# Vision tower on one core: attention one slot sooner, routing split over three engines, injects and states in pairs

## The diff under test

- Attention: in a TensorE slot the scores go ahead of other work, the maxima, the turned scores and the values go one slot sooner, and VectorE does the maxima after the scan and the inject of the slot instead of before. The matmul that spreads B goes one slot sooner. The fillers are dealt out anew (31 in a round before, 32 after).
- Routing: VectorE keeps 12 of its 25 steps; GpSimd gets 10 small ones and ScalarE two more, in slots 15 to 21. The comparisons with the maximum use unnormalised exponentials and a steep ReLU.
- Injects: two slots are multiplied by one VectorE instruction of 128x1024. States: GpSimd writes two columns by one instruction every second slot.
- The first layer norm of chunk c+2 goes 8 or 9 slots later on three engines; its three parts on GpSimd move from slots 13, 18 and 21 to 22, 26 and 29. The softplus steps on GpSimd (SOFT) go from slots 12 to 19 to slots 12 and 15 to 21.
- A three-column copy into `xnT` goes from VectorE to ScalarE.

```diff
-AT = {"S": [9, 11, 13, 15], "max": [10 + _w for _w in range(NW)],
-      "T": [19, 20, 22, 23, 25, 26, 28, 29], "P": [21, 21, 24, 24, 27, 27, 30, 30]}
-FILLERS = {7: 4, 8: 5, 11: 5, 16: 1, 23: 6, 24: 1, 25: 1, 26: 5, 27: 2, 30: 1}
+AT = {"S": [9, 11, 13, 15], "max": [9 + _w for _w in range(NW)],
+      "T": [18, 19, 21, 22, 24, 25, 27, 28], "P": [20, 20, 23, 23, 26, 26, 29, 29]}
+FILLERS = {6: 2, 7: 4, 8: 5, 11: 5, 16: 1, 23: 6, 24: 1, 25: 3, 26: 3, 29: 2}
+SOFT = (12, 15, 16, 17, 18, 19, 20, 21)
...
             def attend_first(k, s):
...
-                if s == 18:
+                if s in AT["S"]:
+                    scores(k, 2 * AT["S"].index(s))
+                if s == 17:
                     use = A["top"]
...
             def attend(k, s):
...
-                if s in AT["S"]:
-                    scores(k, 2 * AT["S"].index(s))
...
-                    if has(c) and n == 14:
+                    if has(c) and n == 13:
                         spread_b(c, odd, 1)
-                    if has(c + 1) and n == 30:
+                    if has(c + 1) and n == 29:
                         spread_b(c + 1, 1 - odd, 0)
...
             def prepare(k, q, n):
+                if n == 1:
...
+                    act.activation(xnT[:, 0:3], xnT[:, CH:CH + 3], ACT.Copy, scale=col("keep", k, k + 1))\
+                       .then_inc(tail_kept.sem, 1)
...
+                if n == 16:
+                    act.wait_ge(route_pool.sem, route_pool.at(k, 1))
                     act.activation(rt[:, 2, :, :], rt[:, 1, :, :], ACT.Exp).then_inc(route_act.sem, 1)
+                    act.activation(rt[:, 3, :, :], rt[:, 1, :, :], ACT.Relu, scale=1e34, bias=1.0).then_inc(route_act.sem, 1)
+                if n == 19:
+                    act.wait_ge(route_pool.sem, route_pool.at(k, 5))
+                    act.activation(rt[:, 13, :, :], rt[:, 8, :, :], ACT.Relu, scale=1e38, bias=1.0).then_inc(route_act.sem, 1)
+                    act.wait_ge(route_dve.sem, route_dve.at(k, 7))
                     act.activation(st_f[:, 14, :], st_f[:, 13, :], ACT.Exp).then_inc(route_act.sem, 1)
...
             def feed(k, n):
                 h = n // NU
-                dve.wait_ge(xd_in[n % 8].sem, xd_in[n % 8].at(k, 16 * (n // 8) + 16))
+                for i in (n, n + 1):
+                    dve.wait_ge(xd_in[i % 8].sem, xd_in[i % 8].at(k, 16 * (i // 8) + 16))
                 if n % NU == 0:
                     dve.wait_ge(b_full.sem, b_full.at(k, h + 1))
-                dve.tensor_tensor(xd[:, n % 8, :], xd[:, n % 8, :], b_ps[:, :], ALU.mult).then_inc(injected.sem, 1)
+                pair = xd[:, n % 8:n % 8 + 2, :]
+                dve.tensor_tensor(pair, pair, b_ps[:, :].unsqueeze(1).to_broadcast([128, 2, BAND]), ALU.mult)\
+                   .then_inc(injected.sem, 1)
...
                 if n == 15:
...
                     dve.tensor_reduce(st[:, 10, :], rt[:, 0, :, :], X_AXIS, ALU.max).then_inc(done.sem, 1)
...
+                if n == 17:
+                    dve.wait_ge(route_pool.sem, route_pool.at(k, 2))
+                    dve.tensor_reduce(st[:, 16, :], rt[:, 4, :, :], X_AXIS, ALU.max).then_inc(done.sem, 1)
+                    dve.tensor_reduce(st[:, 11, :], rt[:, 2, :, :], X_AXIS, ALU.add).then_inc(done.sem, 1)
+                    dve.wait_ge(done.sem, done.at(k, 2))
+                    dve.tensor_tensor(rt[:, 5, :, :], rt[:, 4, :, :], wide_of(16), ALU.is_equal).then_inc(done.sem, 1)
                     dve.wait_ge(done.sem, done.at(k, 3))
...
                     dve.reciprocal(st[:, 12, :], st[:, 11, :]).then_inc(done.sem, 1)
...
+                if n == 18:
+                    dve.wait_ge(route_pool.sem, route_pool.at(k, 4))
+                    dve.tensor_reduce(st[:, 17, :], rt[:, 7, :, :], X_AXIS, ALU.max).then_inc(done.sem, 1)
                     dve.wait_ge(done.sem, done.at(k, 6))
...
+                    dve.scalar_tensor_tensor(out=st[:, 13, :], in0=st[:, 17, :], scalar=-1.0, in1=st[:, 12, :],
+                                             op0=ALU.add, op1=ALU.mult).then_inc(done.sem, 1)
+                if n == 20:
+                    dve.wait_ge(route_act.sem, route_act.at(k, 4))
+                    dve.tensor_scalar(st[:, 15, :], st[:, 14, :], 1.0, None, ALU.add).then_inc(done.sem, 1)
+                    dve.wait_ge(route_pool.sem, route_pool.at(k, 6))
+                    dve.tensor_reduce(st[:, 18, :], rt[:, 9, :, :], X_AXIS, ALU.max).then_inc(done.sem, 1)
...
+                    dve.reciprocal(st[:, 19, :], st[:, 15, :]).then_inc(done.sem, 1)
...
+                    dve.tensor_tensor(rt[:, 10, :, :], rt[:, 9, :, :], wide_of(18), ALU.is_equal).then_inc(done.sem, 1)
+                if n == 21:
+                    dve.wait_ge(route_pool.sem, route_pool.at(k, 9))
                     dve.tensor_copy(w_parts[:, :, 0, :], rt[:, 13, :, :]).then_inc(done.sem, 1)
...
+                    if has(c):
+                        scan(c, n)
+                    if n % NU == NU - 1 or (n % 2 == 0 and n % NU != NU - 2):
+                        near = ahead(c, n, 1 + (n + 1) % 2)
+                        if near:
+                            feed(*near)
                     if has(k):
                         maxima(k, s)
...
+                if n % 2:
+                    g, last = group(n - 1), hs[:, (n - 1) % 4:(n - 1) % 4 + 2, BAND - 1]
+                    pair = state[:, g:g + 5:4]
+                    if h == 0:
+                        pool.tensor_copy(pair, last).then_inc(stated.sem, 1)
+                    else:
+                        pool.tensor_tensor(pair, last, col("keep")[:, k + 1:k + 2].to_broadcast([128, 2]),
+                                           ALU.mult).then_inc(stated.sem, 1)
...
             def normalize(k, n):
-                if n == 13:
+                if n == 22:
                     pool.wait_ge(ln1_dve.sem, ln1_dve.at(k, 1))
                     center(k, hid, st_a, cen, ln1_pool)
-                if n == 18:
+                if n == 26:
                     pool.wait_ge(ln1_act.sem, ln1_act.at(k, 4))
...
-                if n == 21:
+                if n == 29:
                     pool.wait_ge(ln1_act.sem, ln1_act.at(k, 7))
...
-                if 12 <= n < 20:
+                if n in SOFT:
+                    step, h = divmod(SOFT.index(n), 2)
...
+            def route(k, n):
...
+                if n == 15:
+                    pool.wait_ge(route_dve.sem, route_dve.at(k, 1))
+                    step(1, 0, wide_of(10), ALU.subtract).then_inc(done.sem, 1)
+                if n == 16:
+                    pool.wait_ge(route_act.sem, route_act.at(k, 2))
+                    step(4, 3, rev, ALU.mult).then_inc(done.sem, 1)
+                if n == 17:
+                    pool.wait_ge(route_dve.sem, route_dve.at(k, 4))
+                    step(6, 2, rt[:, 5, :, :], ALU.subtract).then_inc(done.sem, 1)
+                    pool.wait_ge(done.sem, done.at(k, 3))
+                    step(7, 6, rt[:, 5, :, :], ALU.subtract).then_inc(done.sem, 1)
+                if n == 18:
+                    pool.wait_ge(route_dve.sem, route_dve.at(k, 6))
+                    step(8, 7, wide_of(17), ALU.subtract).then_inc(done.sem, 1)
+                if n == 19:
+                    pool.wait_ge(route_act.sem, route_act.at(k, 4))
+                    step(9, 13, rev, ALU.mult).then_inc(done.sem, 1)
+                if n == 20:
+                    pool.wait_ge(route_dve.sem, route_dve.at(k, 11))
+                    step(11, 10, wide_of(14), ALU.mult).then_inc(done.sem, 1)
...
+                    step(12, 11, rt[:, 5, :, :], ALU.add).then_inc(done.sem, 1)
...
+                    step(13, 12, wide_of(19), ALU.mult).then_inc(done.sem, 1)
+                if n == 21:
+                    pool.wait_ge(route_dve.sem, route_dve.at(k, 12))
+                    pool.tensor_tensor(w_parts[:, :, 1, :], rt[:, 13, :, :], w_parts[:, :, 0, :].bitcast(F32),
+                                       ALU.subtract).then_inc(done.sem, 1)
```

More of the change, by code:

```diff
@@ L255, in tower @@
         decayed = sig("decayed", SLOTS)
-        injected = sig("injected", SLOTS)
+        injected = sig("injected", SLOTS // 2)
         scanned = sig("scanned", SLOTS)
         weighted = sig("weighted", SLOTS)
-        stated = sig("stated", SLOTS)
+        stated = sig("stated", SLOTS // 2)
         y_quads = sig("y_quads", 8)
@@ L266, in tower @@
         ln2_pool = sig("ln2_pool", 7)
-        route_dve = sig("route_dve", 25)
-        route_act = sig("route_act", 2)
+        route_dve = sig("route_dve", 12)
+        route_pool = sig("route_pool", 10)
+        route_act = sig("route_act", 4)
         weighed = sig("weighed", 2 * EP)
@@ L431, in spread_b @@
                 if h or past(k - 1):
-                    pe.wait_ge(injected.sem, injected.at(k, NU * h))
+                    pe.wait_ge(injected.sem, injected.at(k, NU // 2 * h))
                 pe.matmul(b_ps[:, :], col("wb"), xz[:, q, h, :], start=True, stop=True).then_inc(b_full.sem, 1)
```

(77 more changed lines are left out.)

26 lines of the change are left out of this document (2 added, 24 removed).

## The computation

```python
# windows of 8x8 tokens, 8 heads of 8 channels
q, k = rope(q), rope(k)
attn = softmax(q * scale @ k.T); h = (attn @ v) @ proj_w.T + proj_b
# layer norm, then a Mamba block (D_INNER 128, D_STATE 16) over the tokens of an image
dA = exp(delta * A); x_db = (x_branch * delta) * B_t
h_t = dA_t * h_t-1 + x_db_t;  y_t = sum_n h_t * C_t        # the scan, 128*16 states
# layer norm, then 6 experts of three matmuls, of which the router takes 2 per token
expert_logits = softmax(relu(f @ router_w1) @ router_w2)
top_w, top_i = top_k(expert_logits, 2); w = softmax(top_w)
combined = sum over the 2 experts of w * expert(f)
```

## Where the time went without the edit

| | before |
|---|---|
| time, median of 3 | 1894.16 us |
| the profiled execution | 1909.17 us |
| its span | 1907.4 us |
| PE busy | 1406.5 us (74%) |
| DVE busy | 1355.3 us (71%) |
| POOL busy | 1210.2 us (63%) |
| ACT busy | 1036.6 us (54%) |
| mean granted TensorE clock | 0.792 |

### One profiled run, no edit

The page is one execution under the profiler, slowest core; times in us unless marked ns, Lnnn a source line. Parts: engine busy times, 40 slices in busy tenths (PEclk is TensorE's granted clock), DMA queues, the critical chain, the costliest instruction groups (busy, mean ns, idle before and its releaser), DMA issues. The chain is left out here.

```text
span 1907.4 us, 27554 instructions
## 1 busy us (share of the span) xinstructions
PE 1406.5 (74%) x8708; PEld 642.9 (34%) x8708; DVE 1355.3 (71%) x1835; ACT 1036.6 (54%) x1909; POOL 1210.2 (63%) x1667
## 2 busy tenths in 40 slices
PE   3775768786969778686968778686968778676565
PEld 1552424151524324152524324252523424121211
DVE  1112787868688787868788777878787787978941
ACT  2224646565655646565655646565565656565432
POOL 2113586767676675766777675767776676877651
PEclk9857978797968879696878878697877778687765
DMA  2003685666667575766756575676756476777820
GB/s 64 3 12 89 164 248 143 200 177 168 189 163 188 135 208 152 192 179 164 195 155 188 138 207 163 174 188 174 190 155 184 137 207 168 198 201 213 220 72 6
DMA packets 215209, 303.86 MB, mean 159 GB/s; under 512 B 79436, under 2 KB 79640, under 8 KB 214936
## 3 DMA queue, kind: packets, MB, share of 16 engines
q1 hardware_dynamic: 215064, 302.10, 57.5%
HBM read 274.75 MB, written 20.97 MB: 155 GB/s over the span
## 5 line engine op out<-in xcount | busy, mean ns | idle before, releaser
L1285 POOL TENSOR_TENSOR hc<-hs,c_rep 128x512 f32<-128x512 f32 x512 | 651.8, 1273 | 380.8 <-DVE hs L1035 380.5
L1035 DVE TENSOR_TENSOR_SCAN hs<-bank,state,xd 128x512 f32<-128x512 f32 x512 | 651.5, 1276 | 56.9 <-issue 49.5
L787 ACT ACTIVATE bank<-dl,a_neg 128x512 f32<-128x512 f32 x512 | 351.5, 688 | 377.3 <-DVE hs L1035 371.1
L1026 DVE TENSOR_TENSOR xd<-xd,bank 128x512 f32<-128x512 f32 x512 | 337.4, 664 | 62.8 <-PE bank L433 62.8
L553 PE MATMUL bank<-q_diag,k_heads 128*128 128x128 f32 x1024 | 199.6, 320 | 6.5 <-ACT top_row L780 5.0
L553 PEld LDWEIGHTS bank<-q_diag,k_heads 128*128 128x128 f32 x1024 | 171.7, 207 | 62.3 <-issue 52.3
L448 PE MATMUL bank<-hc,wts 128*32 128x512 f32 x1024 | 182.6, 774 | 4.6 <-POOL hc L1285 4.1
L714 PE MATMUL bank<-e,wts 64*64 64x512 f32 x384 | 85.6, 975 | 125.9 <-ACT e L967 125.9
L1055 DVE TENSOR_REDUCE neg_max<-bank 128x8 f32<-128x512 f32 x128 | 87.0, 688 | 106.9 <-PE bank L541 106.2
L438 PE MATMUL bank<-top_sel,zeros 128*128 128x512 bf16 x496 | 154.1, 427 | 0.0
L541 PE MATMUL bank<-k_heads,q_diag 64*64 64x512 f32 x512 | 91.2, 789 | 79.5 <-DVE neg_max L1055 47.4
(11 more groups left out here) (175 smaller groups left out, 2500.6 us busy)
## 6 DMA issues: line engine op xcount, KB each, us to landing
xd<-xdel_rows SPq DMA_DIRECT2D x512, 256.0 KB, 4.1
dl<-delta_rows SPq DMA_DIRECT2D x512, 256.0 KB, 3.8
delta_rows<-delta SPq DMA_DIRECT2D x16, 512.0 KB, 6.8
xdel_rows<-xdel SPq DMA_DIRECT2D x16, 512.0 KB, 3.7
xin<-in_x_dram SPq DMA_DIRECT2D x32, 128.0 KB, 2.5
q_diag<-rot SPq DMA_DIRECT2D x64, 64.0 KB
out_dram<-res SPq DMA_DIRECT2D x256, 16.0 KB
k_heads<-rot SPq DMA_DIRECT2D x128, 16.0 KB
```

The costliest lines, as they stand in the source:

```text
L787: act.activation(decay_ps[n % 2][:, :], dl[:, n % 4, :], ACT.Exp, scale=a_neg[:, g:g + 1])\
L1026: dve.tensor_tensor(xd[:, n % 8, :], xd[:, n % 8, :], b_ps[:, :], ALU.mult).then_inc(injected.sem, 1)
L1035: dve.tensor_tensor_scan(hs[:, n % 4, :], decay_ps[n % 2][:, :], xd[:, n % 8, :], state[:, g:g + 1], ALU.mult, ALU.add).then_inc(scanned.s ...
L1285: pool.tensor_tensor(hc[:, n % 8, :], hs[:, n % 4, :], c_rep[:, BAND * h:BAND * h + BAND], ALU.mult)\
```

## A guess before measuring

No engine bounds a whole round: VectorE bounds routing, with GpSimd close behind, and TensorE the crowded attention. 5 + 2.5 + 0.5 - 2 = 6 us a round, 96 us in all, gives 1798 us; range 1725 to 1870.

## On the chip

New time over old: 0.9691, so faster.

The changed kernel takes 1835.24 us (median of 4 runs, 1825.47 to 1842.12) beside 1892.87 us for the kernel before on the same chip: a ratio of 0.9691, 95% interval 0.9645 to 0.9738, or 58 us less. A round in the middle went from 107.2 to 103.6 us. (Slots 31 to 10 run from the last slot of one round to slot 10 of the next.)

The account below looks back on a forecast made before the run.

Parts of the forecast that it names:

- The layer norm, sized at -2 us a round: On GpSimd, normalising passes meet the weighing of experts; with some 5 us more GpSimd becomes the bound, charged 2 us.
- The routing, sized at 5 us a round: In the routing stretch, steps leaving VectorE save some 8 us a round, new steps and hand-overs return about 3.
- eight dear steps counted as leaving: VectorE's dearest routing steps that leave, 0.77 to 1.27 us each for at most 48 elements per partition, some 8 us a round.
- The attention one slot sooner, sized at 2.5 us: Takes work from TensorE's crowd into the stretch with room; 2.5 us a round counted, not the whole 7.7 us wait.
- The pairs (two injects, or two columns of `state`, by one instruction), sized at 0.5 us: Paired injects save about 1 us of VectorE a round, half of it where it counts.
- The strongest way to end slower: Three-engine routing stops VectorE every slot, eating its gain; GpSimd's load delays scans 2 us a round: 1926 us; slower 0.08.

## Afterwards

### Why the prediction was right in its direction and too high in its gain

A round is 32 slots with one scan on VectorE in each; slots 31 to 10 run from the last of one round to slot 10 of the next. The prediction gave 6 us a round, 96 us in all; the measured gain was 58 us, 3.6 us a round. The outcome is a gain of 127 us less a cost of 68 us, and the cost is one part: the first layer norm, which the change moved 8 or 9 slots later. With the layer norm alone put back the kernel took 1767.4 us, against 1894.5 us for the kernel before and 1835.2 us for the changed one. That the direction came out right was in part luck: measured singly in the changed kernel, the four terms of its sum (routing, attention, pairs, layer norm) add up to a loss of about 1 us a round (2.1 + 0 + 1.2 - 4.2, if they may be added). So the gain came from what the sum left out, the order of scan and maxima above all, and from how the parts work together.

- **The layer norm, sized at -2 us a round, cost 4.2** (68 us over 16). The place was named rightly: GpSimd also weighs the outputs of the experts there. What was missed is that TensorE waits for it. TensorE runs its list in order, and its third expert layer stood 2.78 us for GpSimd just ahead of its densest work; behind the gap its granted clock was 0.60 for 8.1 us. Slots 31 to 2 of that round took 17.7 us, and 12.4 us at clock 1.00 in a round of the kernel with the layer norm back. In both kernels TensorE has nearly the same matmuls there (127 and 130). The scans also waited for GpSimd directly, to hand on their last column (`state`): 48.5 us over 10.5 rounds, and 0.2 us with the layer norm back. In that round this wait was 3.30 us, and a longer one of VectorE for TensorE followed it (5.39 us, and 2.39 us with the layer norm back); how the 4.2 us divide between the two was not measured.
- **The routing, sized at 5 us a round, gave 2.1** (33 us: 1868.5 with the routing alone back on VectorE). It was counted as VectorE's time, and VectorE did lose that: in slots 15 to 21 it was busy 28.8 us before and 19.7 after, and 6.2 of these 9.1 us are the routing. (Of the eight dear steps counted as leaving, two comparisons stayed in changed form, and one still took 1.02 us.) But those slots shrank by only 2.9 us, because VectorE, busy 28.8 of 30.8 us in them, was not their only bound: with the routing back in the changed kernel it works 6.2 us more there and the slots are 28.1 us instead of 27.9. What binds them instead was not isolated; with the attention alone back they fell to 25.1 us. With both layer norm and attention in their old slots the routing gave 42 us, 2.6 a round, nearly all of it in these slots (28.7 to 26.2 us).
- **The attention one slot sooner, sized at 2.5 us, gave nothing.** The wait of 7.7 us before the reciprocal that ends it did go, as forecast (0.5 us), but slots 31 to 10, where it lay, did not shrink for it: with the attention alone back the wait was 7.2 us again, those slots took 42.8 against 43.0 us, and the kernel was 18 us faster. With the layer norm back in its old slots, the kernel took 1767.4 us with the attention sooner and 1772.2 us with it in its old slots. The prediction did say that TensorE's work there stays; nothing of the 2.5 us was found.
- **The pairs (two injects, or two columns of `state`, by one instruction), sized at 0.5 us, gave 1.2** (1854.9 us with both written singly).
- **The order of scan and maxima was not in the sum at all.** With VectorE's maxima of the attention scores ahead of the scan again the changed kernel took 1954.8 us, 3.1% slower than before the change. That is the price of one order with the maxima a slot sooner; in their old slots (layer norm and attention back) the order is worth 20 us, 1792.4 against 1772.2. VectorE's waits before a maximum were 4 us a round before the change and are nearly as long after it; behind the scan they no longer hold the scan of their slot.
- **The strongest way to end slower**, hand-overs that stop VectorE in every slot, came true in part: 3.4 us a round before one reduction of the routing (35.9 us over 10.5 rounds). The routing still gained, so the hand-overs did not eat it all. Its other half, scans delayed by GpSimd's new load, came true too: the waits for `state` above are 4.6 us a round. Its time of 1926 us does not follow from the sum: with the routing's 5 us gone and 2 us more of delay, the gain of 6 becomes a loss of 1 us a round, some 1910 us.

What stays open: with layer norm and attention in their old slots the rest of the change gains 121 us. Routing (42), order (20) and pairs (20, measured in the changed kernel) are 82 of it, if they add up. Some 39 us belong to the smaller moves together (softplus steps on GpSimd and their stores later, the copy into `xnT` on ScalarE, the query addition a slot later), or to how the parts help each other; they were not tried one by one.

### What to carry to other kernels

In this program of slots that each engine runs in order, what counted most was not how much work left the busiest engine, but which wait stood ahead of which work in each engine's list: put the instruction that others wait for (here the scan) ahead of one that may have to wait (here the maximum), and change that order before anything is pulled sooner. Work moved to other slots must not land ahead of something that TensorE needs just when it turns dense: here a gap of under 3 us and the lower clock behind it went with some 5 us more in those slots. And a wait that disappears is a gain only when the sum of the slots around it shrinks; look at the sum.

### What the runs showed of the hardware

Two comparisons of the split routing, of the same 128x48 form on VectorE, took 1016 and 193 ns on average in the trace after. At the first, GpSimd is at work on passes of 1.27 us; at the second it stands, since its next step needs the result (it waited 28.1 us over 11 rounds for it). In the kernel before, eight routing steps on VectorE took 0.77 to 1.27 us each, and reductions of the same elements 0.2 us; four more two-input steps took 0.21 to 0.27 us, and in a round of that trace (from 929 us on) these fell where GpSimd stood or worked on steps of 0.2 us. On GpSimd such a step took 0.27 to 0.29 us. So in these traces a tiny two-input step on VectorE cost up to about a whole GpSimd pass where GpSimd was busy. The Trainium skill, "SBUF — State Buffer", section "Who interferes with whom", says that a VectorE instruction with two inputs in SBUF contends with a GpSimd instruction that reads SBUF. The means of 1016 and 193 ns agree with that.
